# The attention's hardware loop goes over pairs of heads: 16 rounds written out in its body in place of 8

### What is the reference?

```python
def reference(x, ...):
    xn = _layernorm(x)
    qkv, z = xn @ W_qkv.T, xn @ W_z.T
    beta = sigmoid(xn @ W_b.T)
    decay = exp(-softplus(xn @ W_a.T + dt_bias) * exp(A_log))
    qkv = causal_depthwise_conv(qkv, conv_w)          # 4 taps along the tokens
    q, kk, v = split_heads(qkv)                       # 16 heads of q and k, 32 of v
    kk = kk / max(norm(kk), 1e-12)
    def step(state, (q_t, k_t, v_t, b_t, d_t)):       # scan over the 1024 tokens
        delta = (v_t - k_t @ state) * b_t
        state = state * d_t + outer(k_t, delta)
        return state, q_t @ state
    out = rmsnorm(o, norm_w) * silu(z)
    s = out @ W_out.T
    g = silu(ffn(xn))                                 # 4-bit weights, gate and up and down
    return x + s * g
```

### Which lines change?

The loop runs over eight pairs of heads, and its body holds the sixteen rounds of a pair. The head's number h is computed from the pair's. Steps, their order, their data and their semaphores stay as they were, and the weights of the next head are loaded at the start of each head as before (`head_start`).

```diff
-            with eng.Fori(0, HEADS) as h:
-                head_start(h)
-                for r in range(0, HEAD_STAGES, 2):
-                    base = eng.snap(h * HEAD_STAGES + r)
-                    made = {}
-                    for i in range(2):
-                        go(base, made, i, lambda n: (r + n) % HEAD_STAGES * SPAN, r + i, h)
+            with eng.Fori(0, HEADS // 2) as pair:
+                for hh in range(2):
+                    h = eng.snap(pair * 2 + hh)
+                    head_start(h)
+                    for r in range(0, HEAD_STAGES, 2):
+                        base = eng.snap(h * HEAD_STAGES + r)
+                        made = {}
+                        for i in range(2):
+                            go(base, made, i, lambda n: (r + n) % HEAD_STAGES * SPAN, r + i, h)
```

### What does the profiler show before the change?

How to read it: one execution, slowest core, us unless ns; L and a number is a source line. 1 busy time by engine, 2 the same in 40 slices (tenths; PEclk the granted TensorE clock), 3 DMA queues, 4 the chain that set the end, 5 groups by cost and what they waited for, 6 DMA issues and landing times. The chain is left out here.

```text
span 6102.3 us, 237442 instructions
## 1 busy us (share of the span) xinstructions
PE 5443.3 (89%) x100930; PEld 4209.1 (69%) x100930; DVE 4293.0 (70%) x8494; ACT 3087.8 (51%) x9389; POOL 1347.7 (22%) x1047
## 2 busy tenths in 40 slices
PE   4299979999999999999999999999999999999995
PEld 1188767777777777777777777777777777777774
DVE  6733347777777777777777777777777777777776
ACT  2133335555555555555555555555555555555553
POOL 0000012222222222222222222222222222222221
PEclk7599989999999999999999999999999999999997
DMA  1100000000000010000010000000000001000002
GB/s 36 59 7 7 10 29 17 21 17 17 24 17 21 17 24 17 24 14 24 17 24 16 21 17 24 17 21 17 21 20 17 21 17 24 17 21 17 24 17 93
DMA packets 198573, 135.69 MB, mean 22 GB/s; under 512 B 46657, under 2 KB 180545, under 8 KB 197057
## 3 DMA queue, kind: packets, MB, share of 16 engines
q1 hardware_dynamic: 195328, 116.01, 7.3%
q10 hardware_dynamic: 2176, 4.19, 0.2%
HBM read 108.63 MB, written 11.53 MB: 20 GB/s over the span
## 5 line engine op out<-in xcount | busy, mean ns | idle before, releaser
L790 POOL TENSOR_SCALAR_AFFINE_SELECT decay<-decay 128x1024 f32<-128x1024 f32 x130 | 147.6, 1135 | 3476.2 <-DMA decay<-g_rows 3476.2
L1142 DVE SCALAR_TENSOR_TENSOR conv<-raw,cw,conv 128x512 f32<-128x512 f32 x1167 | 904.4, 775 | 6.3 <-ACT conv L1032 1.7
L1241 DVE SCALAR_TENSOR_TENSOR state<-state,st,SC 128x128 f32<-128x128 f32 x1024 | 309.8, 344 | 449.2 <-PE SC L968 447.9
L1105 ACT ACTIVATE o_squares<-o 128x128 f32<-128x128 f32 x1024 | 308.4, 302 | 532.2 <-DVE o L1247 532.0
L1088 ACT ACTIVATE o_in<-SC,st 128x128 f32<-128x128 f32 x1024 | 319.6, 363 | 445.2 <-PE SC L950 445.2
L871 PEld LDWEIGHTS LV<-w_c,u_c 32*32 32x32 f32 x33024 | 340.4, 105 | 240.3 <-issue 237.7
L1080 ACT ACTIVATE sz<-SC 128x512 f32<-128x512 f32 x256 | 152.9, 597 | 654.9 <-PE SC L844 654.9
L987 PE MATMUL SC<-o,wo 128*128 128x512 f32 x1024 | 473.2, 605 | 9.4 <-DVE o L1258 6.1
L844 PE MATMUL PJ<-xhi,w_hi 128*128 128x512 f32 x1042 | 462.1, 443 | 20.6 <-DVE w_lo L1127 20.6
L871 PE MATMUL LV<-w_c,u_c 32*32 32x32 f32 x33024 | 406.5, 194 | 59.5 <-issue 56.3
L867 PE MATMUL LV<-t_c,off_c 32*32 32x32 f32 x33024 | 401.8, 194 | 32.0 <-issue 27.5
(11 more groups left out here) (170 smaller groups left out, 13103.7 us busy)
## 6 DMA issues: line engine op xcount, KB each, us to landing
decay<-g_rows SPq DMA_DIRECT2D x260, 256.0 KB, 4.4
w_raw<-in_w_kqv SPq DMA_DIRECT2D x17, 512.0 KB, 4.0
z_raw<-in_w_z SPq DMA_DIRECT2D x17, 256.0 KB, 4.1
wo<-in_w_out SPq DMA_DIRECT2D x17, 256.0 KB, 3.2
ffn_gate<-fg SPq DMA_DIRECT2D x8, 512.0 KB, 3.1
xb<-in_xT SPq DMA_DIRECT2D x8, 512.0 KB, 4.6
gb<-ffn_gate SPq DMA_DIRECT2D x8, 512.0 KB, 5.9
out<-gb ACTq DMA_DIRECT2D x8, 512.0 KB, 5.5
```

The source lines that it names most:

```text
L1105: ins = act.activation(o_squares[:, p, :], o[:, 2 * c + p, :], ACT.Square, accum_out=osq[:, 2 * c + p:2 * c + p + 1])
L1142: dve.scalar_tensor_tensor(out=conv_out(f, x), in0=frm, scalar=cw[:, x, tap:tap + 1], in1=conv_out(f, x), op0=ALU.mult, op1=ALU.add)\
L1241: ins = dve.scalar_tensor_tensor(out=state[:, p, :], in0=state[:, p, :], scalar=st[f][:, EGC, 2 * c + p:2 * c + p + 1], in1=SC[0][:, p * P ...
```

### How long did it take before?

| | |
|---|---|
| time, median of 3 runs | 6088.19 us (6082.67 to 6093.78) |
| the profiled execution: time, span | 6104.34 us, 6102.3 us |
| mean granted TensorE clock | 0.971 of full speed |
| TensorE matmul (PE) busy | 5443.3 us, 89% |
| TensorE weight load (PEld) busy | 4209.1 us, 69% |
| VectorE (DVE) busy | 4293.0 us, 70% |
| ScalarE (ACT) busy | 3087.8 us, 51% |
| GpSimd (POOL) busy | 1347.7 us, 22% |
| instructions | 237442 |
| DMA queues of the kind "instruction" | 13.47 MB and 2.02 MB |

### What was predicted before the run?

The attention was taken as bound by TensorE, busy for 89% of the span. From 6088 us, eight jumps fewer at 3.5 to 3.9 us each (28 to 31 us) gave 6059 us, in a range of 6045 to 6077.

### What happened to the run time?

New time over old: 0.9955, so close to no change.

The kernel takes 6060.88 us (median of 11 runs, 6045.62 to 6078.0) against 6085.99 us before (11 runs, 6074.68 to 6094.15). The ratio is 0.9955, with a 95% interval of 0.9942 to 0.9967: 25 us faster, between 20 and 35 us. Of the 57 us, 44 are idle time of TensorE and 13 are time in matmuls: the same 100930 matmuls are busy for 5430.7 us, where it was 5443.3 us, at a mean granted clock of 0.973 after and 0.971 before.

The account below looks back on a forecast made before the run.

Parts of the forecast that it names:

- What a jump costs: TensorE at the loop's jump back: 3.9 us by one place, 3.5 us by the mean of the gaps.
- TensorE sets the end here, so the gaps should come off in full: TensorE's gaps at the eight jumps taken away: 8 x 3.5 to 3.9 = 28 to 31 us come off.
- A little more where a gap is followed by a lower clock: Matmuls behind a jump's gap at a lower clock: a little more time comes back, not counted.
- The added register instructions: A few register instructions added per head, taken as costing nothing.
- The way to a slower time: Longer body doubles the 56.3 us of straight-code gaps before line 871: 6115 us; chance of slower 0.04.

### Why was the prediction right?

- **The time and its direction.** 6059 us were forecast, 29 us below the 6088 us then known, and 6060.88 us were measured against 6085.99 us, ratio 0.9955 (0.9942 to 0.9967). The main cause is the one named: each jump back over the long loop body stops the engine, and 8 of the 15 jumps are gone. From the last matmuls of a round to the first inverse step of the next TensorE takes 8.87 us at a jump and 4.57 us in straight code, 4.3 us a jump. With groups of four heads, 3 jumps in place of 15, the kernel took 6034.83 us against 6092.27 us, so the gain follows the number of jumps.
- **What a jump costs, forecast as 3.5 to 3.9 us.** This was read from the idle gaps and one place. The mean over 15 places is 4.3 us, and the measured gains are 2.5 to 4.4 us a jump for pairs of heads and 3.8 to 5.2 us for groups of four. The forecast price lies a little low, and within what the times can tell for pairs.
- **"TensorE sets the end here, so the gaps should come off in full."** This step was right only because the edit changed all five engines at once, and in that it was luck. VectorE stalls some 3 us at its own jump at the same time, and TensorE's next matmul on the state waits until VectorE, behind that jump, has taken the product of the gate projection out of the bank that the matmul writes. With TensorE alone looping over pairs the kernel took 6106.04 us against 6092.27 us, slower by 0.23%: TensorE ran on, waited 3.1 to 3.6 us for VectorE, and was granted 0.81 to 0.91 of its clock behind these waits. With all the others in pairs and TensorE not, it took 6094.17 us, no change. With TensorE and VectorE in pairs it took 6069.6 us, ratio 0.996, the whole gain. The prediction looked at one engine's gap and not at what stood still beside it.
- **A little more where a gap is followed by a lower clock, named and not counted.** It is there: TensorE's busy time for the same matmuls fell from 5443.3 to 5430.7 us with pairs and to 5425.6 us with groups of four, and the mean granted clock over the runs was 0.972 and 0.973, with 0.969 in the kernel before when it was run beside the groups of four. How much of the gain is clock and how much idle time was not separated by a run; the 4.3 us a jump alone, 8 x 4.3 = 34 us, are at the upper end of the 20 to 35 us measured.
- **The added register instructions, taken as nothing.** The profile counts 237362 instructions after and 237442 before, and the steps at the middle of a pair take the same 4.57 us as any others.
- **The way to a slower time, gaps in straight code twice as costly.** This did not happen: the largest group of them, in front of one of the lines with the 32x32 inverse steps, has 44.5 us after and 56.3 us before. But such gaps depend on where the code lies. The kernel before with 100 semaphore counts that nobody waits for put ahead of TensorE's loop took 6145.16 us in one run beside 6082.05 us, with a gap of 1.94 us in a head's seventh round that was not there before; only some 14 us are the counts themselves. The risk was real, and these pairs did not meet it.
- **Why a jump stops an engine.** A jump alone does not: 128 added jumps over a few instructions made no gap at their places (in front of the gate projection 22.2 us in 12 gaps, against 20.5 us in 13), at 6072.27 us in one run. It is the jump to code far back. The Trainium skill, "Runtime: NRT & Kernel Launch", section "Instruction fetch mechanics", states that instructions are brought in by DMA in blocks of 16 KiB, ahead of their use and in sequence, and that a taken branch out of the present window forces a fetch of the target's block before execution goes on. By that rule, the trace agrees: near jumps are free, far ones cost, and the larger instruction queue moved 13.47 MB in 822 packets, 16.4 KB each.
- **Whether the stalls are these fetches.** The packets fit in number and in time. That queue has 822 packets in the kernel before and 801 with pairs, 794 with groups of four, and 806 with pairs and the 128 near jumps. With the code of the kernel before shifted by 100 instructions, the second gap of a jump vanished from its place, as a border between two blocks would, and the queue has 807 packets, 15 fewer, as one less at each of the 15 jumps would give. At the first jump of the kernel before, two packets have landed at 1203.08 and 1206.75 us, and TensorE's two gaps end at 1204.77 and 1208.10 us. All 30 gaps at the jumps, and all 99 gaps over 0.5 us of the attention in which TensorE waits for nothing that the profile names, end 1.1 to 1.8 us behind such a landing; of arbitrary moments 11% lie so. VectorE's work starts again 1.7 to 1.9 us behind the landing of an 8 KB packet of the other instruction queue at all 15 jumps. No record names the instruction that a packet brings, so this is shown by times and counts alone.

### What carries over to other kernels?

Price a hardware loop's jump back over a long body by comparing the same steps across the jump and inside the body; here it is 4.3 us a jump, and with bodies of two heads and of four it came back within the error of the times. Look for every engine that jumps at the same time, and take the jumps away on all engines that feed one another, since shortening one side alone moves the wait to the other; here that even cost 14 us. Short loops of a few instructions can stay: 128 of them made no gap here.

### What did the runs show of the hardware that was not expected?

- One idle stretch of TensorE of 3.1 to 3.6 us was followed by a lower granted clock (0.81 to 0.91 over the next 18 us) at all eight places where TensorE, alone in pairs, waited for VectorE. Two gaps with seven matmuls between them, as at the jumps of the kernel before, were followed by full speed at twelve of 15. It is no fixed rule: a gap of 3.13 us at a jump of the kernel after, at 4710.7 us, was followed by 1.00.
- Shifting a loop's code by 100 instructions, with the same work, took 6145.16 us beside 6082.05 us in one run each, of which some 14 us are the 100 instructions: stalls in straight code move with the code, and where they land decides what they cost. In the trace TensorE's idle time rose by 5 us and its busy time by 36 us, at a mean granted clock of 0.963.
- Semaphore counts that nobody waits for add up: 100 of them in a row held TensorE for some 14 us, 0.15 us each.
